# Writing out the 15-pass loop of a kernel's first part on all five engines

**Trace summary.** The page is one execution under the profiler, slowest core; times in us unless marked ns, Lnnn a source line. Parts: engine busy times, 40 slices in busy tenths (PEclk is TensorE's granted clock), DMA queues, the critical chain, the costliest instruction groups (busy, mean ns, idle before and its releaser), DMA issues.

```text
span 4456.9 us, 103105 instructions
## 1 busy us (share of the span) xinstructions
PE 3894.0 (87%) x29823; PEld 2546.1 (57%) x29823; DVE 2883.1 (65%) x7301; ACT 2356.6 (53%) x4519; POOL 2682.7 (60%) x3113
## 2 busy tenths in 40 slices
PE   4999999999999999999999999994099999999996
PEld 3665756657566575665756657562055555555553
DVE  4664756647566475664756647563088888888885
ACT  2454454544545455454554545542076666666664
POOL 3454556545565455654556545564567777777777
PEclk9999999999999999999999999996599999999998
DMA  4111211112111121111211112110122222222221
GB/s 101 29 33 28 58 33 40 40 29 58 33 40 40 29 58 34 40 39 29 57 32 41 39 30 57 34 38 13 30 78 74 75 76 76 73 75 76 75 65 28
DMA packets 498955, 215.61 MB, mean 48 GB/s; under 512 B 370755, under 2 KB 472632, under 8 KB 498538
## 3 DMA queue, kind: packets, MB, share of 16 engines
q1 hardware_dynamic: 434794, 157.05, 14.7%
q0 software_dynamic: 63744, 53.26, 4.2%
HBM read 91.70 MB, written 89.99 MB: 41 GB/s over the span
## 4 chain that ended last, share of the span: by engine, by line
PE 43%; issue 15%; DVE 13%; POOL 10%; DMA 9%; ACT 4%; SPq 3%; DVEq 2%; POOLq 1%; ACTq 0%
DMA out_y<-orow,ids 8%; PE banks L1548 4%; PE banks L1625 3%; PE banks L1579 3%; POOL rows_scratch L717 3%; POOL k_heads L686 3%; PE banks L1611 3%; POOL out_y L778 2%; PE banks L1561 2%; DVE weighed L1461 2%; POOL v_heads L697 2%; PE banks L1589 2%; PE banks L1614 2%; PE banks L1652 2%; PE banks L1641 2%
## 5 line engine op out<-in xcount | busy, mean ns | idle before, releaser
L717 POOL DMA_INDIRECT rows_scratch<-rows,pos_u x1096 | 1070.4, 977 | 789.1 <-issue 400.6
L778 POOL DMA_INDIRECT out_y<-orow,ids x896 | 929.3, 1037 | 327.5 <-issue 240.3
L990 ACT ACTIVATE g<-banks,bst 128x512 f32<-128x512 f32 x896 | 565.5, 684 | 195.3 <-PE banks L1895 195.1
L686 POOL TENSOR_SCALAR k_heads<-k_sb,const 128x392 f32<-128x392 f32 x516 | 322.6, 638 | 471.7 <-ACT k_sb L816 437.5
L822 ACT ACTIVATE probs<-probs 128x392 f32<-128x392 f32 x512 | 273.1, 536 | 628.2 <-DVE probs L1097 616.0
L1895 PE MATMUL banks<-xs,wst 128*128 128x512 f32 x1792 | 472.4, 406 | 68.7 <-DVE bst L1425 61.1
L1548 PE MATMUL banks<-k_heads,q_diag 128*128 128x196 f32 x2048 | 463.3, 349 | 40.6 <-POOL k_heads L686 28.0
L1906 PE MATMUL banks<-g,w2st 128*64 128x512 f32 x1792 | 433.9, 605 | 0.0
L1895 PEld LDWEIGHTS banks<-xs,wst 128*128 128x128 f32 x1792 | 319.9, 188 | 170.2 <-issue 106.4
L697 POOL TENSOR_SCALAR v_heads<-v_tok,const 128x256 f32<-128x256 f32 x516 | 281.2, 565 | 164.3 <-DVE v_tok L1086 145.0
L1548 PEld LDWEIGHTS banks<-k_heads,q_diag 128*128 128x128 f32 x2048 | 327.9, 191 | 62.3 <-DVE probs L1097 32.0
(11 more groups left out here) (237 smaller groups left out, 7342.4 us busy)
## 6 DMA issues: line engine op xcount, KB each, us to landing
v_all<-v_tok SPq DMA_DIRECT2D x1032, 32.0 KB
rl<-rows_scratch SPq DMA_DIRECT2D x224, 136.0 KB, 2.1
w2st<-in_W2pair SPq DMA_DIRECT2D x224, 128.0 KB
x_in<-in_x SPq DMA_DIRECT2D x272, 98.0 KB
rows_scratch<-pad SPq DMA_DIRECT2D x16, 1632.0 KB, 8.7
rows_scratch<-rows,pos_u POOLq DMA_INDIRECT x1096, 2.2
out_y<-orow,ids POOLq DMA_INDIRECT x896
rows_scratch<-pad SPq DMA_DIRECT2D x1, 4352.0 KB, 17.4
```

What stands on the lines that cost most here:

```text
L686: last = nc.gpsimd.tensor_scalar(k_heads[:, c % 2, :, h, :], k_sb[:, 0], headmask[:, h:h + 1], 1.0, ALU.mult, ALU.mult)
L717: nc.gpsimd.indirect_dma_start(rows_dram, bass.IndirectOffsetOnAxis(ap=pos_u[:, col:col + 1], axis=0), rows[:, col, :], None, bounds_check ...
L778: nc.gpsimd.indirect_dma_start(out_rows, bass.IndirectOffsetOnAxis(ap=ids[:, k % 4, r:r + 1], axis=0), orow[:, k % 4, r, :], None, bounds_ ...
L990: nc.scalar.activation(g[:, k % 2, j, :], bank(j), ACT.Gelu, bias=bst[:, k % 2, j % 2, j // 2:j // 2 + 1]).then_inc(g_done.h, 1)
```

**Timings so far.**

| | us |
|---|---|
| median of 3 runs | 4460.31 |
| lowest, highest | 4454.93, 4463.27 |
| the profiled execution: time, span | 4458.8, 4456.9 |
| TensorE matmul busy in the span | 3894.0 (87%) |
| VectorE busy | 2883.1 (65%) |
| POOL busy | 2682.7 (60%) |
| ScalarE busy | 2356.6 (53%) |
| instruction DMA, two queues | 3.77 MB and 1.53 MB |

**Reference program.**

```python
# L0: attention in 7x7 windows plus depthwise convolutions, then a feed-forward and a layer norm
qkv = xw @ qkv_w.T + qkv_b                    # windows of 49 tokens, 4 heads of 16
v = 0.1 * v + shortcut
attn = softmax(q @ k.T * 16 ** -0.5)
x_spa = 0.25 * (attn @ v + conv3(v) + conv5(v) + conv7(v))
xo = 0.2 * x_spa + v
xo = 0.5 * (silu(xo @ ffn_in_w.T) @ ffn_out_w.T) + xo
x = layernorm(xo) * ln_g + ln_b
# L1: the recurrence and the routed experts
t = x + L1_attn(layernorm(x))                 # tanh steps: tanh(W_ih x + b + W_hh h)
t = t + L1_ffn(layernorm(t))                  # top 2 of 8 experts, gelu, weighted sum
```

**Patch.** On each of the five engines the hardware loop `Fori(0, ITERS - 1)` of the first part becomes a Python loop, so that the 15 turns stand one behind the other in the program. `i` is an integer in them: each wait is on a constant, no register is added to and nothing jumps. The order of the instructions that compute, their operands and the waits themselves stay. The loops of the second part stay too.

```diff
@@ -594,7 +594,7 @@
         store_pads(rows_dram[0:PAD_FIRST * BLOCK], PAD_FIRST)
-        with sp.Fori(0, ITERS - 1) as i:
+        for i in range(0, ITERS - 1):
             iteration(i, True)
         iteration(ITERS - 1, False)
@@ -759,7 +759,7 @@
         attention_part(0, False)
-        with pool.Fori(0, ITERS - 1) as i:
+        for i in range(0, ITERS - 1):
             first_heads(i)
             attention_part(Next(i), True)
         first_heads(ITERS - 1)
@@ -964,7 +964,7 @@
         attention_part(0, False)
-        with act.Fori(0, ITERS - 1) as i:
+        for i in range(0, ITERS - 1):
             token_part(i)
             attention_part(Next(i), True)
         token_part(ITERS - 1)
@@ -1386,7 +1386,7 @@
         attention_part(0, False)
-        with dve.Fori(0, ITERS - 1) as i:
+        for i in range(0, ITERS - 1):
             token_part(i)
             attention_part(Next(i), True)
         token_part(ITERS - 1)
@@ -1855,7 +1855,7 @@
         first_part(0, False)
-        with pe.Fori(0, ITERS - 1) as i:
+        for i in range(0, ITERS - 1):
             last_part(i)
             first_part(Next(i), True)
         last_part(ITERS - 1)
```

**Predicted.** TensorE, over 90% busy at about 185 us a pass, was taken to set the first part's pace. 14 jumps x 2.19 us = 31 us, nothing for register work or other engines: 4460.3 - 31 gives 4429 us, range 4408 to 4444 us.

**After the run.** Run time went down by 0.78%.

The written-out kernel takes 4419.57 us (median of 10 runs, 4411.97 to 4432.90) against 4456.13 us of the kernel before in the same comparison: a ratio of 0.9922, 95% interval 0.9908 to 0.9936, which is 29 to 41 us less. The profiled execution took 4427.2 us with a span of 4424.7 us.

The account below looks back on a forecast made before the run.

Parts of the forecast that it names:

- A jump costs TensorE 2.19 us: First part, last variance to first L1614: 26.46 us with the jump, 24.27 us without; 2.19 us a jump, not 3.27 us.
- 14 jumps give 31 us: TensorE's first-part loop jumps back 14 times; 14 x 2.19 = 31 us were to be saved.
- Register work costs TensorE nothing: First-part score matmuls: 0.232 us written out, 0.226 us looped; constants bring at most a fraction of a microsecond a pass.
- The other engines count for nothing: First-part loops of the other four engines: they jump where they wait for TensorE, so nothing was counted.
- Straight code is fetched no worse: Instruction fetch: at 5.3 MB the loop body can't be staying in place, so straight code should not fetch much more.
- The rival that new code in each turn stalls TensorE by 3 us a pass: 15 turns of new code fetched worse: stalls cost 45 us against 31 us, ending at 4475 us; no own chance given.

**Why the prediction was close.**

The main cause of the outcome is that TensorE no longer jumps back. With TensorE's loop alone written out the kernel took 0.9920 and, in a second comparison, 0.9922 (0.9907 to 0.9937) of the time before, the same as the whole change (0.9922, 0.9908 to 0.9936). With all other engines written out and TensorE's loop kept it took 0.9997 (0.9983 to 1.0011).

**A jump costs TensorE 2.19 us: right.** The prediction did not take the idle gap of 3.3 us as the gain, since a wait for VectorE lay under it, and compared the distance to a later matmul in a pass with and without the jump (26.46 and 24.27 us). In the written-out kernel the same pass has 24.28 us, and VectorE ends a gap of 2.08 us. Over the 14 passes of three executions each the distances are 26.65 and 24.53 us on average, 2.1 us apart. TensorE's branch is itself in the trace: taken, it lasts 3.3 to 3.9 us in the kernel before, and 79 ns the one time that it is not taken. Part of the price is the clock: in the pass compared, the granted clock was 0.50 (1.2 GHz) for 6.8 us after the longer gap and for 3.4 us after the shorter one. Over the passes of the three executions each it was 6.8 us in 38 of 42 with the jump and in 10 of 42 without. But with TensorE alone written out it was 6.8 us in 14 of 28 passes, though the gaps were no longer, so the gap alone does not set it. With 12 of TensorE's 14 jumps gone and its register work kept, the first part ended (by its last logits matmul) 22.7 us earlier than the mean of the kernel before, where 12 x 2.19 gives 26.3 us. By the Trainium skill, "Runtime: NRT & Kernel Launch", Instruction fetch mechanics, code is fetched ahead in sequence only, and a taken branch to code outside what the engine holds has to wait for a DMA. The traces agree: a jump back left 3.3 us in which nothing was waited for, and the gap closed where the jump was gone.

**14 jumps give 31 us: close, and in part by luck.** 36.6 us were measured between the medians, with an interval of 29 to 41 us. The forecast took the second part as unchanged and all of the gain as TensorE's jumps. In the profiles the first part ended 41 us earlier (means of three executions each), 10 us more than forecast, and the second part became longer, from 1224 and 1233 us to 1244 and 1242 us. The two misses have opposite signs and cancel in part.

**Register work costs TensorE nothing: not settled.** The step compared the busy time of a score matmul in written-out and looped attention (0.232 and 0.226 us). That shows what a matmul takes once it runs, not how late a wait is cleared. It also took the 2.2 us of idle time before this one group of matmuls for all that TensorE idles in that stretch of 100 us, which is 5.9 us (94.1 us busy). With five passes a turn on TensorE (waits in registers, 2 jumps) the kernel took 4438.47 us against 4421.82 us with TensorE written out, timed on one chip, and its first part ended 12 us later, of which two jumps are 4.4 us. But TensorE idled 197.0 us in that first part (from 380 us to its last logits matmul), against 193.5 and 196.3 us in two executions written out, no more than two jumps explain. The rest is the same matmuls taking longer (2431.9 us against 2425.8 and 2418.1 us), with 130 us at the half clock against 116 and 102 us. Three executions of the kernel before differ by as much without any change (160, 147 and 123 us). So no wait for the register work shows, and why the whole is 16.6 us apart where two jumps give 4.4 us stays open.

**The other engines count for nothing: right in the sum, wrong in the parts.** They were said to jump where they wait for TensorE. In the trace of the kernel before, VectorE's next recorded instruction starts 3.0 to 3.2 us after each of its 14 taken branches and ScalarE's 2.4 to 2.7 us after, against 0.3 us on GpSimd and SyncE; where a branch was not taken it was 0.1 us on all four. Their writing out brought the last logits matmul from 2996.9 us (mean of two, TensorE alone written out) to 2990.5 us (mean of three, all written out, one of them with its later code moved), and with TensorE's loop kept from a mean of 3031.6 us to 3012.9 us. TensorE's idle time in the first part fell by 22 us by this with its loop kept (217.3 us on average to 195.7 us) and by 10 us without it (194.9 to 184.9 us), so these engines do hold it up; whether by their jumps or their register work was not separated. But the second part became slower: 1244, 1242 and 1243 us in the three executions with those engines written out and nothing added, against 1224 to 1235 us in the six with their code of the second part where it stood before, or a multiple of 256 instructions away from there. This was not foreseen, and with TensorE's loop kept it took the whole gain (0.9997).

**Straight code is fetched no worse: right for the first part.** The rival that new code in each turn stalls TensorE by 3 us a pass did not come (its own sum is 4474 us, not 4475 us): TensorE's idle time in the first part fell from 217 to 185 us on average. The instruction packets carried 4.55 MB, less than the 5.30 MB of before, which fits loop bodies that had been fetched again in each pass.

**The second part became slower, most likely by where its code stands.** Instructions added between the parts of the old kernel, in time in which the engines wait, moved the code of the second part to where the written-out kernel has it (modulo 256 instructions) and cost 0.24% (0.11 to 0.37%), 11 us, with the loops of the first part untouched. The opposite move in the written-out kernel brought its second part from 1243 to 1226 us. On VectorE the cast of the weights starts 0.67 us after the instruction ahead of it at the old place and 0.79 us after it at the new one, in two of the eight blocks of each turn, and moving the code swaps these numbers in both kernels. So much is shown. That the fixed delays shift VectorE and GpSimd against each other, so that GpSimd's scatters take 1059 ns on average and not 1037 ns, fits the rows (896 x 22 ns is 19.7 us), but was not isolated. And one profile speaks against the place as the whole cause: the old kernel with moved code had a second part of 1231.6 us where 1240 us were expected, with VectorE's new delays and scatters of 1045 ns; it was the fastest of the twelve executions whose median is slower. The written-out kernel with moved code ended its first part 11 to 14 us later, with that code unchanged: TensorE had 123 us at the half clock there, against 113 and 102 us, which by half the difference would be 5 to 10 us (an estimate), and idled 3 us more. The Trainium skill, "Advanced Engine Details and Errata", ISA Cache, has lines of 16KB, 256 instructions; the runs agree in that a shift chosen modulo 256 gives each kernel the pattern of the other, while no shift by another number was tried.

**What to carry to other kernels.**

Read the price of a jump from the distance between two landmarks in a pass with and in one without it, on the engine that sets the pace: the idle gap alone (3.3 us) would have promised half as much again as came (2.2 us). Look at the branch itself too: the record of a taken branch lasted 3.3 to 3.9 us where the jump was dear and 0.2 us in TensorE's loop of the second part. If the pacing engine is one of five, write out that engine's loop first: here it gave the whole gain with one fifth of the edit. Before explaining 10 us between two profiles, compare TensorE's idle time and its time at each clock: the idle time of one program repeated within 4 us, its busy time did not. Where a program grows or shrinks, look at the untouched loops behind it too, since 131 to 215 harmless instructions per engine ahead of such a loop moved the whole by 0.2%.

**What the runs showed of the hardware beyond that.**

A jump back on TensorE took 3.3 to 3.9 us in the first part's loop, whose turn has 3273 recorded instructions, and about 0.2 us (median 208 ns) in the second part's loop, whose turn has some 470. On VectorE (514 recorded instructions a turn) 3.0 to 3.2 us and on ScalarE (368) 2.4 to 2.7 us passed to the next instruction, on GpSimd (286) and SyncE (132) 0.3 us.

The same loop of instructions ran at 1224 to 1235 us or at 1242 to 1244 us with its code at one place or another in the program, with one exception at 1231.6 us. It is a loop that is hardly fetched anew (in the profile of before, 14 of the 417 instruction packets of the two queues fall into the 1224 us from its first matmul on), so the delays sit in code that the engines already hold.

The two profiles of the kernel before agree in their span (4456.9 and 4457.5 us) and differ by 8.4 us in the first part and by 9.2 us, the other way, in the second; a third execution of the same first part ended it at 3022.7 us, 18 us ahead of the latest, with 123 us at the half clock against 160 us and the same idle time. A difference of 10 us between parts of two profiles needs a second pair.
